# Who multiplies the gated update by the old residual: VectorE or GpSimd

## What was changed

GpSimd makes the product, by the same kind of operation and into the same buffer. Its stream has `gated(v+1)` ahead of the product of unit v. VectorE loses the product, and with it one `some(chain, 2)` in each of the last four rounds; its `square_sums(v)` still waits for the product. The steps of the chain that were dealt out there are taken up by the later calls.

```diff
+            def update_products(v):
+
+                pool.wait_ge(ga_ready, v + 1)
+                pool.wait_ge(r3_done, nn(v - 1))
+                G.tensor_tensor(SQ3[v % 2][:, 2, :].rearrange("p (u e) -> p u e", u=2), unit(GA, v), x1_unit(v), ALU.mult).then_inc(xg_ready, 1)
+
+            gated(0)
             for v in range(UNITS):
-                gated(v)
+                if v + 1 < UNITS:
+                    gated(v + 1)
+                update_products(v)
...
-            def update_products(v):
+            def update_sum(v):
 
                 dve.wait_ge(ga_ready, v + 1)
-                V.tensor_tensor(SQ3[v % 2][:, 2, :].rearrange("p (u e) -> p u e", u=2), unit(GA, v), x1_unit(v), ALU.mult).then_inc(xg_ready, 1)
-
-            def update_sum(v):
-
                 V.reduce_sum(R3[:, 3, TILES * v:TILES * (v + 1)], tiles(cols(GA, v, GW)), AX.X)
...
             def sum1(v):
 
-                update_products(v)
                 update_sum(v)
                 square_sums(v)
...
                 if v < UNITS:
                     product_out(v)
                     some(chain, 3)
-                update_products(v - 1)
-                some(chain, 2)
                 update_sum(v - 1)
                 some(chain, 3)
                 square_sums(v - 1)
```

## The computation

```python
attn_t = g_msa * logmap0(attn_out)
x = mobius_add(residual, expmap0(attn_t))

def mobius_add(x, y):
    x2 = jnp.sum(x * x, -1, keepdims=True)
    y2 = jnp.sum(y * y, -1, keepdims=True)
    xy = jnp.sum(x * y, -1, keepdims=True)
    num = (1 + 2 * xy + y2) * x + (1 - x2) * y
    den = (1 + 2 * xy + x2 * y2).clip(EPS)
    return num / den
```

## Where the time went without the edit

| | |
|---|---|
| time, median of 3 runs | 485.09 us (482.22 to 489.54) |
| the profiled execution, its own time | 485.04 us |
| its span in the trace | 483.0 us |
| TensorE busy | 298.4 us (62%) |
| VectorE busy | 337.8 us (70%) |
| ScalarE busy | 252.9 us (52%) |
| GpSimd busy | 140.0 us (29%) |
| `product_out`, line 1315, eight times | 304.8 to 333.1 us (first and last start) |
| the product by the residual, line 1320, eight times | median 682 ns, 306.9 to 338.9 us |
| `gated`, line 726, eight times | median 1460 ns, least 1262 ns |

### One profiled run, no edit

One profiled execution on the slowest core, in us unless ns is written; L12 is line 12 of the kernel. 1 busy time (PEld: TensorE's weight loads), 2 busy tenths in 40 slices (PEclk: granted clock), 3 DMA queues, 4 the chain that ended last, 5 costly groups with the idle time before them and its releaser, 6 DMA issues.

```text
span 483.0 us, 11357 instructions
## 1 busy us (share of the span) xinstructions
PE 298.4 (62%) x4161; PEld 208.4 (43%) x4161; DVE 337.8 (70%) x1140; ACT 252.9 (52%) x568; POOL 140.0 (29%) x132
## 2 busy tenths in 40 slices
PE   4389799875043656645999988631006877888400
PEld 3155455453022344534667756621003655666400
DVE  0025758989989877775356645799988876677884
ACT  1123233220042876776899966747054556656734
POOL 2000354446423666544000000422001136462400
PEclk9577767565755987775799989986557899999855
DMA  4533720000000011101122343300000000000033
GB/s 110 130 89 85 168 62 5 3 1 1 0 0 24 25 26 37 36 24 38 32 72 75 84 113 81 94 2 1 0 1 0 2 0 1 1 1 1 1 87 88
DMA packets 35120, 19.34 MB, mean 40 GB/s; under 512 B 3488, under 2 KB 34240, under 8 KB 35072
## 3 DMA queue, kind: packets, MB, share of 16 engines
q1 hardware_dynamic: 35072, 18.71, 15.1%
HBM read 12.04 MB, written 6.65 MB: 39 GB/s over the span
## 4 chain that ended last, share of the span: by engine, by line
DVE 27%; issue 24%; PE 22%; POOL 9%; ACT 6%; SPq 5%; DMA 5%; POOLq 0%; DVEq 0%; ACTq 0%
PE ps L1744 7%; PE ps L1754 3%; PE ps L1731 2%; PE ps L1569 2%; PE ps L1674 2%; DMA Vb<-v_scratch 2%; ACT X L892 2%; DMA x_st<-in_x_dram 1%; POOL UP L674 1%; DVE R L1330 1%; DVE HS L1180 1%; PE ps L1659 1%; POOL QK L736 1%; POOL QK L741 1%; POOL QK L734 1%
## 5 line engine op out<-in xcount | busy, mean ns | idle before, releaser
L776 ACT ACTIVATE hsT<-ps 128x32 f32<-128x32 f32 x128 | 25.2, 197 | 77.6 <-PE ps L1569 77.6
L857 ACT ACTIVATE Pb<-ps 128x1024 f32<-128x1024 f32 x64 | 61.9, 1022 | 7.0 <-PE ps L1731 6.7
L1659 PE MATMUL ps<-ident,UP 128*128 128x128 f32 x64 | 13.4, 348 | 67.8 <-issue 35.9
L1569 PE MATMUL ps<-hsT,wh_sb 128*32 128x32 f32 x1016 | 40.3, 232 | 6.2 <-ACT hsT L776 3.5
L1682 PE MATMUL ps<-wqkv_sb,uT 128*128 128x384 f32 x64 | 30.1, 607 | 22.4 <-ACT uT L799 22.4
L1659 PEld LDWEIGHTS ps<-ident,UP 128*128 128x128 f32 x64 | 8.9, 174 | 74.0 <-issue 44.8
L726 POOL TENSOR_TENSOR QK<-QK,ada 128x512 f32<-128x512 f32 x8 | 11.8, 1478 | 99.7 <-DVE QK L1315 99.6
L1569 PEld LDWEIGHTS ps<-hsT,wh_sb 128*32 128x32 f32 x1016 | 24.6, 127 | 36.3 <-ACT hsT L776 35.3
L1744 PE MATMUL ps<-Pb,Vb 128*32 128x128 f32 x1024 | 37.2, 289 | 3.7 <-DMA Vb<-v_scratch 3.2
L1209 DVE COPY x_st<-ps 128x512 f32<-128x512 f32 x32 | 22.1, 691 | 24.7 <-PE ps L1744 24.7
L1812 PEld LDWEIGHTS ps<-w_sb,Pb 128*128 128x128 f32 x256 | 31.3, 192 | 6.7 <-issue 6.7
(11 more groups left out here) (260 smaller groups left out, 800.5 us busy)
## 6 DMA issues: line engine op xcount, KB each, us to landing
v_scratch<-Vaug SPq DMA_DIRECT2D x16, 144.0 KB, 2.5
Vb<-v_scratch SPq DMA_DIRECT2D x32, 72.0 KB, 2.1
x_st<-in_x_dram SPq DMA_DIRECT2D x32, 64.0 KB, 2.7
X<-in_x_dram SPq DMA_DIRECT2D x16, 128.0 KB, 3.6
o_scratch<-ob SPq DMA_DIRECT2D x32, 64.0 KB, 2.0
out_dram<-X SPq DMA_DIRECT2D x16, 128.0 KB, 2.5
ada<-ada_scratch SPq DMA_DIRECT2D x4, 384.0 KB, 5.7
U<-o_scratch SPq DMA_DIRECT2D x8, 128.0 KB, 2.8
```

The costliest lines, as they stand in the source:

```text
L776: A.activation(hsT[par][:, s * N:(s + 1) * N], ps[:, par, s * N:(s + 1) * N], ACT.Tanh).then_inc(h_ready, 1)
L857: A.activation(Pb[par][:, 2 * hf:2 * hf + 2, :, :].rearrange("p g j q -> p (g j q)"), ps[:, bank:bank + 2, :].rearrange("p g c -> p (g c)" ...
L1569: ins = mm(ps[c:c + 32, par, s * N:(s + 1) * N], wh_sb[:, c:c + 32], rhs, start=False, stop=s == STEPS - 1, skip_group_check=True)
L1659: ins = turn(ps[:, bank, k * P:(k + 1) * P], UP[par][:, k, 0:D], ident[:, :])
```

## On the chip

Run time went up by 2.0%.

The changed kernel took 494.12 us (median of 4 runs, 490.75 to 495.96) against 485.3 us of the kernel before (4 runs, 482.22 to 489.54): a ratio of 1.0195, 95% interval 1.0102 to 1.0288 (the two medians alone give 1.018). It is slower; whether by more or by less than 2% the interval leaves open.

What follows compares the result with a forecast made beforehand. VectorE was taken to set the pace behind attention, then a loop through VectorE and GpSimd. A 6.5 us loss plus 2.8 us (3.5 held up, less 2.4 saved, plus 1.7 later tanh) gave 9.3, taken as 9: 494 us, between 489.5 and 498.

Steps and rivals of the forecast that it cites:

- That VectorE sets the pace behind attention: Behind attention, VectorE's large operations follow one another nearly without a gap, one round taking 2.93 us.
- The loop: First four units: bias addition, gating, product and joint sum wait in a circle, 4.6 us per round, costing about 6.5 us.
- A second GpSimd operation per unit holding up a second small operation of the chain: From unit 5 on, GpSimd's product delays another small VectorE operation, four times about 0.9 us, 3.5 us more.
- Four products gone from VectorE: In the second part, VectorE no longer makes four products, which saves 2.4 us.
- The later tanh: Second part: chain advances two steps fewer per round, so tanh follows the joint sum; copy and w_o product 1.7 us later.
- The delay reaching the end: Everything after the stage depends on VectorE's chain, so the whole 9.3 us delay reaches the kernel's end.
- The sum: First four units 6.5 us plus second part 2.8 us give 9.3 us, of which 9 was taken.
- The way to the other side: GpSimd's product ends before VectorE needs it; eight products of 0.6 us come off, giving 480 us; no separate chance given.

## Review

### Why the prediction was right

The stage spoken of here runs from VectorE's first bias addition behind attention to its first new-residual operation (43.33 us before, 52.45 us after); its second part, from the fourth joint sum on, has the last four units and the chain of small operations.

Forecast were 494 us, between 489.5 and 498; measured 494.12, 8.8 us over before, of a forecast 9. The main cause of the slowdown is a loop through two engines in the first four units. GpSimd makes the product of a unit only after it has gated the next unit, and that gating waits for VectorE's next bias addition; but VectorE's joint sum, which stands between two bias additions, waits for the product. A round went from 2.93 to 4.43 us, with a wait of 2.02 us for the product in it, and the first four units lost 5.83 us of the stage's 9.12. The other 3.29 us were lost in the second part, where GpSimd's second operation per unit held up VectorE's chain of small operations and a tanh came later. With the product put directly behind the gating of its own unit, and nothing else altered, these 5.83 us became a gain of 0.88 us, and the kernel took 485.89 us beside 482.87 us of the kernel before.

The steps of the forecast one by one:

- That VectorE sets the pace behind attention: so it did before the change. Where the products of units 2 to 7 were made by no engine (with the order and the dealing of chain steps put right), the stage was 3.16 us shorter than before and the kernel took 480.27 us, 0.61% less than before. With GpSimd making all products in the better order, GpSimd set the round of the first units (2.59 us, in which the trace shows it never waiting), and not VectorE.
- The loop, put at 4.6 us per round and 6.5 us in all: 4.43 us and 5.83 us. The mechanism was right and the term 0.7 us too large. It added up whole durations and 0.2 us for handing over, while VectorE's next large operation starts about 0.1 us before the end of the one ahead (the joint sum took 1.22 us and the bias addition started 1.14 us after it) and the two hand-overs between the engines took 0.08 and 0.03 us. The first unit lost 1.33 us where 1.5 were put.
- A second GpSimd operation per unit holding up a second small operation of the chain, put at 3.5 us: the changed kernel has seven such operations of 0.71 to 1.26 us where it had three of 1.12 to 1.25 us. Less the some 0.18 us that each takes undisturbed, that is 6.5 us against 3.0, so 3.5 us more.
- Four products gone from VectorE, put at 2.4 us: with no engine making them, the last four units ran 1.88 us shorter than before. This term was too large by 0.5 us, about the difference between the 3.29 us lost there and the 2.8 forecast. It had 0.6 us for each, the distance from the start of the product to the next start; but small operations that depend on one another stand apart anyway, and a part of the product falls into that gap. Between the starts of the same two of them lay 0.72 us with the product between them (320.88 to 321.60) and 0.22 us without it (317.92 to 318.14).
- The later tanh, put at 1.7 us: the wait ahead of the bias addition of unit 6 grew by 1.46 us. With the two chain steps per round taken out of the kernel before and nothing else, the last four units lost 2.22 us; with them put back into the changed kernel, which took 491.39 us, only 1.12 us were won; 0.6 us of this gap of 1.1 is that GpSimd held up the small operations for longer there (8.32 us for seven against 7.72). What the two terms above leave of the 3.29 us is 1.7 us. The part is real, and its size depends on what else fills the round.
- The delay reaching the end: 9.12 us in the stage and 0.5 us behind it, in the two profiled executions.
- The sum: 9.3 us forecast for the stage and 9.12 measured, closer than its terms. That is in part luck, as the loop was put 0.7 us too high and the gain from the four products 0.5 us too high, and the two nearly cancel. That the medians differ by 8.8 us says less still: by the interval of the ratio the difference is anything from 5 to 14 us.
- The way to the other side, that the product is made before VectorE needs it and 480 us result: with the product behind its own unit's gating the first half of this nearly came true: VectorE waited 0.66 us for the first product and 0.18 us for each of the next three, and the first four units ran 0.88 us shorter than before. The gain did not reach the end, since in the second part the GpSimd operations held up the chain and the tanh came late in either order: the time from the fourth joint sum to the new residual was 34.54 us in the changed kernel and 34.60 us in that one, against 31.25 us before.

The holding up follows a pattern in the rows: a small VectorE operation with tiles of SBUF alone that starts just after a GpSimd multiplication has started ends only when the multiplication ends (1.26 us for 128x32 numbers that take 0.19 us otherwise), while the sum of the gated tiles, 0.68 us, ran during a multiplication at its usual length. The Trainium skill, page "SBUF — State Buffer", section "Who interferes with whom", states that GpSimd shares a port pair with VectorE, that VectorE instructions with two SBUF inputs or in a two-port mode contend for it with a GpSimd instruction that reads SBUF, and that whoever issues first keeps it for the whole instruction; a reduction does not contend. The rows agree on both counts, 1.26 and 0.68 us. They also agree on the other order: before, where VectorE's product (0.68 us from 309.87) was running when the gating began at 310.03, the gating took 1.65 us; after, with no such product on VectorE, the mean of the eight gatings is 1272 ns. The row of that gating in the kernel before:

```profile
310.03 1.65 POOL L726 TENSOR_TENSOR QK<-QK,ada 128x512 f32<-128x512 f32 x1 [1.31 <-DVE QK L1315]
```

That the products hold up the chain is shown by leaving them out; that the shared ports are the reason is the page's rule, with which the rows agree, and no run here tested it by itself.

### What to carry to other kernels

Before work is moved to another engine, draw the round through both: a result that is made one unit late by an engine which first waits for the next unit turns two parallel streams into one loop, unless its reader is one unit late as well. Price a GpSimd multiplication not by its own time but by what it holds up on VectorE: here about 1 us of a chain of small operations, against 0.47 us for the product that was taken away. In the first four units, where VectorE ran only bias additions from PSUM and sums, the sum of the gated tiles kept its 0.68 us beside it. And where small steps are dealt out between large ones, taking out a large one must not take its steps along, if some other engine waits for one of them.

### What was not expected

The best order tried still did not pay: with the product behind its own gating and the chain steps dealt as before, GpSimd made all eight products, VectorE none, and the stage was 1.16 us longer than before (44.49 against 43.33 us), the time 0.43% (0.02% to 0.83%) longer.

TensorE slowed without harm. After, its eight products by w_o of one unit took 1.16 us at 311.68 us and 2.07 us at 319.69 us; the granted clock was 0.91 between 305 and 318 us and 0.50 from 318 to 348 us, where it had been 1.00 and 0.61. That is the step from 2.4 to 1.2 GHz. In the longer rounds TensorE had idled up to 2 us ahead of each unit (before, up to 1.5 us). No bias addition of units 2 to 5 waited for it, so no wait of VectorE shows it there; the one of unit 6 follows a product at the low clock in both kernels.
